# Expert blocks released in three phases instead of two, in a state-space and mixture-of-experts kernel

## What was changed

The blocks come in three phases: blocks 0 to 7 from the first four quads, blocks 8 to 15 from the first six, the others from all eight. The second table is made in four parts behind the residuals of blocks 0 to 3, the third behind those of blocks 4 to 7. TensorE's counts of quads 6 and 7 move behind the up products of blocks 0 and 1. The pause before a scatter keeps 512 columns for the first four quads and has 128 columns for the others. GpSimd stores blocks 0 to 3 between the scatters of the last quad, and stores of blocks 0 to 23 have a pause of 128 columns too.

```diff
-EARLY_QUADS = 5
-EARLY_BLOCKS = 12
+PHASE_QUADS = (4, 6, TILES // 4)
+PHASE_BLOCKS = (0, 8, 16)
+TABLES_READY = (1, 4, 12)
+PAUSE, SHORT_PAUSE, PAUSED_STORES = 512, 128, 24
...
# SyncE
-            for n in range(EARLY_QUADS):
+            for n in range(PHASE_QUADS[0]):
                 sp.wait_ge(s_sc[(n + A_BATCH) % BATCH], 64)
             for n in range(4):
                 load_slots(n, rows[n])
             for g in range(4, BLOCKS, 4):
-                if g == EARLY_BLOCKS:
-                    sp.wait_ge(s_be2, 2)
-                    sp.wait_ge(s_first, 2)
-                    for n in range(EARLY_QUADS, QUADS):
+                if g in PHASE_BLOCKS:
+                    phase = PHASE_BLOCKS.index(g)
+                    sp.wait_ge(s_be2, TABLES_READY[phase])
+                    sp.wait_ge(s_first, phase + 1)
+                    for n in range(PHASE_QUADS[phase - 1], PHASE_QUADS[phase]):
                         sp.wait_ge(s_sc[(n + A_BATCH) % BATCH], 64)
...
# GpSimd
+            def apart(columns):
+                pauses[0] += 1
+                nc.gpsimd.memset(pause[:, 0:columns], 0.0).then_inc(s_pause, 1)
+                pool.wait_ge(s_pause, pauses[0])
+            def quad_ready(n):
+                wait_apart(pool, s_pos, n + 1)
+                wait_apart(pool, s_x1, n + 1)
+            def dispatch(n, k):
+                batch = (n + A_BATCH) % BATCH
+                apart(PAUSE if n < PHASE_QUADS[0] else SHORT_PAUSE)
+                pool.indirect_dma_start(slots_dram, ...)
+            def store(n):
+                slot = n % OUT_RING
+                wait_apart(pool, s_f7, n + 1)
+                if n < PAUSED_STORES:
+                    apart(SHORT_PAUSE)
+                pool.indirect_dma_start(out_rows, ...)
...
-            for s in range(QUADS):
-                dispatch(s)
+            for n in range(QUADS - 1):
+                quad_ready(n)
+                for k in range(4):
+                    dispatch(n, k)
+            quad_ready(QUADS - 1)
+            for k in range(4):
+                store(k)
+                dispatch(QUADS - 1, k)
             pool.wait_ge(s_empties, 16)
-            for n in range(BLOCKS):
+            for n in range(4, BLOCKS):
+                store(n)
...
# ScalarE
-            act.wait_ge(s_be2, 3)
             with act.Fori(2, turns) as t:
+                act.wait_ge(s_be2, t + 1)
                 hidden_turn(t, DEEP, True)
...
# VectorE
-                if s - 1 == EARLY_QUADS:
-                    blocks_by_expert(EARLY_QUADS, 0)
...
+                if s - 1 == PHASE_QUADS[1]:
+                    dve.wait_ge(s_pl, PHASE_QUADS[1] * 4)
+                    done(nc.vector.tensor_copy(six_quads, free_row))
+                if s - 1 == PHASE_QUADS[0]:
+                    blocks_by_expert(0)
...
                     moments(new)
-                    if new == 0:
-                        blocks_by_expert(QUADS, EARLY_BLOCKS)
...
+                    part, which = new % 4, new // 4 + 1
+                    if which < len(PHASE_BLOCKS):
+                        (blocks_by_expert, experts_of_blocks, rows_of_kinds, rows_of_blocks)[part](which)
...
# TensorE
-                if s != 2:
+                if s != 2 and s != QUADS:
                     count(s)
...
-            count(QUADS + 1)
             transpose_slots(0, 0)
             transpose_slots(0, 1)
             up(0, 0)
+            count(QUADS)
+            transpose_slots(0, 2)
+            up(0, 1)
+            count(QUADS + 1)
             pe.wait_ge(s_ew, 32)
             pe.wait_ge(s_be2, 1)
             pe.wait_ge(s_sq, QUADS * 4)
             pe.wait_ge(s_x1, QUADS)
-            transpose_slots(0, 2)
-            up(0, 1)
             pe.wait_ge(s_pl, QUADS * 4)
             with pe.Fori(0, BLOCKS // ROWS_RING) as r:
-                pe.wait_ge(s_be2, r + 1)
                 for m in range(ROWS_RING):
                     transpose_slots(r, m + 3)
                     up(r, m + 2)
                     if m % 4 == 0:
+                        pe.wait_ge(s_be2, (r * 3 + 1, r * 5 + 1, r * 4 + 4)[m // 4])
                         experts = table_values(pe, bexp, r * ROWS_RING + m, EXPERTS - 1)
                     down(r, m, experts)
```

More of the change, by code:

```diff
@@ L40 @@
 MANY = 1000.0
-EARLY_QUADS = 5
-EARLY_BLOCKS = 12
-assert EARLY_BLOCKS <= 4 * EARLY_QUADS - (EXPERTS - 1) and EARLY_BLOCKS % 4 == 0
+PHASE_QUADS = (4, 6, TILES // 4)
+PHASE_BLOCKS = (0, 8, 16)
+TABLES_READY = (1, 4, 12)
+assert all(end <= 4 * quads - (EXPERTS - 1) and end % 4 == 0 for quads, end in zip(PHASE_QUADS, PHASE_BLOCKS[1:]))
 QUADS = TILES // 4
+PAUSE, SHORT_PAUSE, PAUSED_STORES = 512, 128, 24
 ROW = DM + 4
@@ L67 @@
 X1_RING = 8
-assert EARLY_BLOCKS == ROWS_RING and BLOCKS == 3 * ROWS_RING + 3
+assert BLOCKS == 3 * ROWS_RING + 3
 def wait_past(engine, semaphore, count):
@@ L165, in build @@
         empty_at = RW[:, 2440:2441].bitcast(U32)
-        pause = RW[:, 2560:3072]
+        pause = RW[:, 2560:2560 + PAUSE]
         X1 = TR[:, 0:4 * X1_RING * ROW].rearrange("p (s k c) -> p s k c", s=X1_RING, k=4)
@@ L191, in build @@
         cnt = late(400, 6 * KINDS).rearrange("p (i e) -> p i e", e=KINDS)
+        six_quads = late(460, EXPERTS)
         erow = EN[:, 2192:2200]
@@ L543, in _ @@
                     group_tables(r, k)
[L546 to L559, removed]
+            pauses = [0]
+            def apart(columns):
[8 more added lines that the diff above has]
+                apart(PAUSE if n < PHASE_QUADS[0] else SHORT_PAUSE)
+                pool.indirect_dma_start(slots_dram, bass.IndirectOffsetOnAxis(pos[:, batch, k:k + 1], 0),
+                                        X1[:, batch, k, :], None).then_inc(s_sc[batch], 16)
+            def store(n):
[3 more added lines that the diff above has]
+                    apart(SHORT_PAUSE)
+                pool.indirect_dma_start(
+                    out_rows, bass.IndirectOffsetOnAxis(XS[:, n % ROWS_RING, TOKEN_COL:TOKEN_COL + 1].bitcast(U32), 0),
+                    F[:, slot, :], None, bounds_check=TOKENS - 1, oob_is_err=False).then_inc(s_out[slot], 16)
             nc.gpsimd.memset(before, 0.0).then_inc(s_cconst, 1)
@@ L583, in _ @@
                 .then_inc(s_empties, 16)
-            for s in range(QUADS):
-                dispatch(s)
-            pool.wait_ge(s_empties, 16)
-            for n in range(BLOCKS):
[L590 to L594, removed]
+            for n in range(QUADS - 1):
[6 more added lines that the diff above has]
+                dispatch(QUADS - 1, k)
+            pool.wait_ge(s_empties, 16)
+            for n in range(4, BLOCKS):
+                store(n)
         @block.scalar
@@ L1128, in kinds_of, with blocks_by_expert @@
                         passed[:, 0:count, :], begun[:, 0:count, :], block_rows[:, 0:count, :])
-            def blocks_by_expert(quads, at):
+            def blocks_by_expert(phase):
+                at, quads, last = PHASE_BLOCKS[phase], PHASE_QUADS[phase], phase == len(PHASE_BLOCKS) - 1
                 if at:
[L1132 to L1135, removed]
+                    new = c(0)[:, 0:EXPERTS] if phase > 1 else taken
+                    done(ts(new, c(3)[:, 0:EXPERTS], -1.0, float(at - PHASE_BLOCKS[phase - 1]), ALU.mult, ALU.add))
+                    done(stt(new, new, 0.0, blocks, ALU.max, ALU.min))
+                    if phase > 1:
+                        done(tt(taken, taken, new, ALU.add))
+                if phase != 1:
+                    dve.wait_ge(s_pl, quads * 4)
+                done(stt(blocks, six_quads if phase == 1 else free_row, 1.0 / P, full_from[:, 1 if last else 0, :], ALU.mult, ALU.subtract))
                 done(ts(blocks, blocks, MAGIC, MAGIC, ALU.add, ALU.subtract))
@@ L1139, in blocks_by_expert, with ends, experts_of_blocks @@
                 done(nc.vector.tensor_tensor_scan(c(2), ones[:, 0:1].to_broadcast([P, KINDS]), c(1), 0.0, ALU.mult, ALU.add))
-            def experts_of_blocks(at, end):
+            def ends(phase):
+                return PHASE_BLOCKS[phase], PHASE_BLOCKS[phase + 1] if phase + 1 < len(PHASE_BLOCKS) else BLOCKS + 1
+            def experts_of_blocks(phase):
+                at, end = ends(phase)
                 count, each_kind, each_block, over, under, rows = kinds_of(at, end)
@@ L1146, in experts_of_blocks, with rows_of_kinds @@
                 done(nc.vector.tensor_reduce(bexpf[:, 0:count], over, AX.X, ALU.add))
-                ts(bexp[:, at:end], bexpf[:, 0:count], EXPERTS - 1.0, None, ALU.min).then_inc(s_be2, 2 if at else 1)
+                ts(bexp[:, at:end], bexpf[:, 0:count], EXPERTS - 1.0, None, ALU.min)\
+                    .then_inc(s_be2, TABLES_READY[phase] - (TABLES_READY[phase - 1] if phase else 0))
                 if at:
                     done(tt(c(4), c(3), c(5), ALU.subtract))
-            def rows_of_kinds(at, end):
+            def rows_of_kinds(phase):
+                at, end = ends(phase)
```

(24 more changed lines are left out.)

## The computation

```python
x = layernorm(x + mixer(x))                      # (8, 512, 128)
top = argmax(x @ gate_w.T + gate_b + expert_bias)
for e in range(8):                               # 128 -> 512 -> 128
    h = relu(x @ w1[e] + b1[e])
    out += (top == e) * (h @ w2[e] + b2[e])
x = layernorm(x + out)
```

## Where the time went without the edit

| | |
|---|---|
| time, median of 3 | 278.45 us |
| the profiled execution's own time | 276.62 us, span 274.9 us |
| busy: PE, PEld, DVE, ACT, POOL | 87%, 79%, 64%, 69%, 53% |
| granted TensorE clock, 170 to 180 us / 180 to 190 us / 190 to 200 us | 0.66 / 0.50 / 0.98 |
| a scatter of 128 rows on GpSimd (L558), mean, and the memset ahead of it (L556) | 0.967 us, 0.539 us |
| the store of a block (L592), mean | 0.987 us |
| VectorE makes the first table (L1135 to L1162) | 166.12 to 169.54 us |
| TensorE waits for the rows of a block (L1435), in all | 6.9 us, twice, longest 6.7 us |

### Profiler output for the unedited kernel

One profiled execution on the slowest core, in us unless ns is written; L12 is line 12 of the kernel. 1 busy time (PEld: TensorE's weight loads), 2 busy tenths in 40 slices (PEclk: granted clock), 3 DMA queues, 4 the chain that ended last, 5 costly groups with the idle time before them and its releaser, 6 DMA issues.

```text
span 274.9 us, 8858 instructions
## 1 busy us (share of the span) xinstructions
PE 240.4 (87%) x2757; PEld 216.5 (79%) x2758; DVE 175.4 (64%) x555; ACT 189.0 (69%) x526; POOL 144.6 (53%) x184
## 2 busy tenths in 40 slices
PE   4799999999997899999889996229988999999970
PEld 1588888888886678888679996219878999999970
DVE  1789993999626455555544778701885665756772
ACT  3979999929699688888456665005747676677750
POOL 6000000300019899999408888888864554455555
PEclk9999999999999999999999999656999999999995
DMA  6649777600199999999382313335746676775510
GB/s 223 187 125 364 288 276 275 264 0 0 41 317 306 309 301 271 327 315 312 92 353 73 113 42 92 130 81 154 226 134 186 204 207 183 206 211 182 170 32 6
DMA packets 54267, 52.06 MB, mean 189 GB/s; under 512 B 4415, under 2 KB 42817, under 8 KB 54114
## 3 DMA queue, kind: packets, MB, share of 16 engines
q1 hardware_dynamic: 51506, 46.65, 55.6%
q0 software_dynamic: 2304, 4.34, 4.5%
q10 hardware_dynamic: 432, 0.79, 0.8%
HBM read 38.14 MB, written 14.07 MB: 190 GB/s over the span
## 4 chain that ended last, share of the span: by engine, by line
PE 45%; ACT 18%; DVE 14%; POOL 12%; issue 7%; DMA 3%; ACTq 0%; SPq 0%; DVEq 0%; POOLq 0%
PE banks L1443 12%; PE banks L1453 11%; PE banks L1336 7%; POOL dispatched_rows L558 7%; ACT BR L649 4%; PE banks L1346 4%; POOL RE L556 4%; PE banks L1350 4%; ACT Z L628 2%; PE banks L1323 2%; ACT RE L639 2%; ACT CR L612 2%; DVE CR L965 2%; DVE BR L876 2%; DVE BR L878 2%
## 5 line engine op out<-in xcount | busy, mean ns | idle before, releaser
L1265 PE MATMUL banks<-Wx,XT 128*128 128x256 f32 x256 | 62.3, 388 | 1.4 <-DVE Wx L849 1.4
L509 POOL TENSOR_TENSOR Wx<-BR,RE 128x384 f32 (+1 forms) x32 | 47.7, 1540 | 27.8 <-PE banks L1265 26.2
L786 ACT ACTIVATE Z<-banks,BR 128x128 f32<-128x128 f32 x156 | 44.8, 374 | 18.9 <-PE banks L1443 16.1
L1265 PEld LDWEIGHTS banks<-Wx,XT 128*128 128x128 f32 x256 | 49.6, 194 | 10.1 <-DVE Wx L849 3.0
L592 POOL DMA_INDIRECT out<-X x39 | 38.5, 987 | 32.9 <-DVE X L1211 17.4
L1443 PE MATMUL banks<-Z 128*128 128x128 f32 x312 | 44.3, 288 | 1.5 <-issue 1.5
L1453 PE MATMUL banks<-BR,Z 128*128 x312 | 41.3, 276 | 1.8 <-issue 1.2
L1443 PEld LDWEIGHTS banks<-Z 128*128 128x128 f32 x312 | 40.4, 202 | 2.3 <-issue 1.9
L1453 PEld LDWEIGHTS banks<-BR,Z 128*128 128x128 f32 x312 | 37.9, 192 | 2.3 <-issue 2.3
L558 POOL DMA_INDIRECT dispatched_rows<-TR,CR x32 | 31.0, 967 | 8.9 <-POOL RE L556 8.9
L1194 DVE TENSOR_TENSOR X<-banks,X 128x128 f32<-128x128 f32 x39 | 11.3, 290 | 22.2 <-PE banks L1453 19.0
(11 more groups left out here) (216 smaller groups left out, 476.1 us busy)
## 6 DMA issues: line engine op xcount, KB each, us to landing
TR<-kernel_rows SPq DMA_DIRECT2D x32, 512.0 KB, 6.4
Z<-w SPq DMA_DIRECT2D x39, 256.0 KB
dispatched_rows<-TR SPq DMA_DIRECT2D x3, 2310.0 KB, 8.6
X<-dispatched_rows SPq DMA_DIRECT2D x39, 66.0 KB
XT<-hidden_t SPq DMA_DIRECT2D x10, 256.0 KB, 3.8
RE<-decay_and_turns SPq DMA_DIRECT2D x2, 1024.0 KB, 7.1
BR<-w SPq DMA_DIRECT2D x1, 2048.0 KB, 8.2
dispatched_rows<-TR SPq DMA_DIRECT2D x1, 1848.0 KB, 7.7
```

The source lines that it names most:

```text
L509: nc.gpsimd.tensor_tensor(BC[:, k, 0:LAGS, :].rearrange("p m (s r n) -> p (m s) r n", s=STRIPS, r=2), Btab[:, :, :, :, :, one].rearrange(" ...
L786: last = nc.scalar.activation(HT[:, j, c * P:c * P + P], bank[UP_BANKS[j]][:, c * P:c * P + P], ACT.Relu, bias=B1[:, bass.ds(experts[j] * ...
L1265: last = mm(bank[X_BANKS[k]][:, j * CHAN:(j + 1) * CHAN], XT[:, slot, at:at + CHUNK], Wx[:, tap, :], start=(tap == 0), stop=(tap == TAPS - 1))
```

## A guess before measuring

TensorE was taken to bound the changed stretch. A 5.5 us wait at block 8 less 3.6 us gained at the start made 1.9 us net, plus perhaps 1 us of half clock: 281.2 us, range 276.0 to 286.0 us.

## On the chip

Change in run time: +1.7%.

The changed kernel takes 283.87 us, median of 10 runs (281.60 to 285.35), beside 279.21 us for the kernel before (10 runs): a ratio of 1.0173, 95% interval 1.0128 to 1.0217. It is slower by 1.7%. The profiled execution took 283.66 us, with a span of 281.9 us against 274.9 us.

A forecast was written before the change was run, and what follows sets the result against it.

The forecast's parts named there:

- Slower, by the stand at block 8: Before block 8: rows wait for VectorE's second table until 201 us, TensorE wants them at 195.5 us and stands 5.5 us.
- Half clock behind the stand: TensorE just after its wait at block 8: perhaps 1 us lost to running at half clock.
- The start: Loop start: first transposition 7.1 us earlier, but quad 6 and 7 counts hold the loop; first down product gains 3.6 us.
- The strongest way to the other side: Loop start: quad 7 doesn't hold it, 7 us kept against 5.5 us of waiting, time 276.9 us; faster had chance 0.25.
- Gaps of the kernel before: TensorE from first down product to last residual before the change: 1.94 us on each of 39 blocks, with hardly a gap.

## Review

### Why the prediction was right, and which term it missed

The main cause of the slower time is the wait for the second table at block 8. VectorE makes that table in four parts behind the residuals of blocks 0 to 3, and TensorE wants block 8 as soon as the down product of block 4 is done. The wait put alone into the kernel before made it 1.6% slower (ratio 1.0156, interval 1.0086 to 1.0226), and taking it alone out of the changed kernel, by making the table while VectorE is idle, brought the ratio from 1.0173 to 0.9992.

- **Slower, by the stand at block 8: right in mechanism and size.** The forecast had the table ready at 198 us, the rows at 201 us and TensorE standing for 5.5 us. The table came at 200.3 us, the rows at 203.0 us, and TensorE stood for 5.22 us.
- **Half clock behind the stand: right, but too small.** The forecast had 1 us. The clock fell to 0.50, and the turn behind the stand took 3.68 us instead of 1.90 us: 1.8 us.
- **The start: 3.6 us forecast, 2.0 us measured.** That the counts of quads 6 and 7, now behind up products, hold the loop was right: with them put back (in a kernel without the stand and the pauses) the first down product came 6.3 us behind the first transposition instead of 10.8 us. But the fourth quad's last scatter started 0.5 us later than before the change (172.70 against 172.16 us), and at half clock the up product and the down product at the loop's start took 2.03 and 1.83 us.
- **The strongest way to the other side was wrong in its premise.** It had the time 1.5 us below the kernel before if the start kept its 7 us against the stand. The first down product kept only 2.0 us of them. And with the early start, no stand and no pauses the ratio was 1.0019 (0.9955 to 1.0084): no gain of the start is to be seen in the time. In that trace TensorE's signals come up to 4.6 us behind the recorded ends of its products near blocks 5 to 8, and VectorE and ScalarE wait for them. What held TensorE there is open.
- **Gaps of the kernel before, taken as nothing.** The forecast had TensorE run with hardly a gap before the change. It had waits of 1.19 and 0.96 us behind block 9 that the changed kernel almost lacks, and between blocks 9 and 18 the changed kernel won 2.1 us back.
- **The missing term: the pauses ahead of the stores.** The forecast didn't price them. A paused store comes every 2.0 us against 1.9 us for a block of TensorE, and rows are loaded into a slot only when its store has landed. Put alone into the kernel before, the pauses made it 1.0% slower (1.0103, 1.0039 to 1.0166). In the changed kernel their share isn't settled: without them it stood at 1.0125 (1.0011 to 1.0240) against 1.0173, and once the stand was out, taking them out as well brought nothing (1.0019 against 0.9992).

So the forecast of 281.2 us, 1.0% above the kernel before, had the direction and the main cause, and was short of the measured 1.7%. That it came this near is in part luck: at block 9 the profiled execution was 4.8 us behind where the forecast's terms make 2.9 us, and two things that weren't in the sum, 2.1 us won back and 4.3 us lost again, came after. The two costs by themselves, 1.6% and 1.0%, make 2.6%; whether the missing 0.9% is the earlier start, an overlap of the two or the width of the intervals, no run tells apart. One reading was off without consequence: the forecast took the residual at 266.18 us in the kernel before for the last; it is that of block 37, and block 38's starts at 267.60 us.

### What to carry to other kernels

When work is released earlier, look at what its second portion waits for: a smaller first portion makes the next decision due sooner. Here the second table stayed behind block 3. Before the change it was finished at 203.2 us for block 12, which was transposed at 208.99 us; after it, at 200.3 us for block 8, which TensorE was ready for at 197.8 us. Make such a table where its engine is idle, here the 4.9 us ahead of the first residual of the changed kernel (in brackets):

```profile
190.94 0.29 DVE L1227 TENSOR_TENSOR X<-banks,X 128x128 f32<-128x128 f32 x1 [4.90 <-PE banks L1481]
```

And before anything is added to a loop that runs beside the bounding engine, compare the new period of the loop with the period of that engine: in the kernel before, 2.0 against 1.9 us was enough to cost 1%.

### What the runs showed of the hardware that was not expected

- GpSimd started a scatter 0.28 us behind its pause, but a store of a block 0.79 to 0.81 us behind a memset of the same size (0.24 us). A store without a pause followed the one ahead of it by 0.30 us at the least, so a pause cost about 0.7 us, three times its memset.
- A stand of 5.22 us cost TensorE a further 1.8 us at the lower clock, and a stand of 2.13 us, in the kernel before with pauses, was followed by a down product of 1.86 us (granted clock 0.56 from 260 to 262 us).
- VectorE stood 7.82 us ahead of the first residual, and 3.38 us ahead of that of block 5, in two kernels without the stand at block 8, the recorded ends of the down products that it needs lying 5.5 and 4.7 us back. The rows name no releaser, but both stands end within 0.1 us of the semaphore event of that product (191.79 and 206.19 us). A modelled end of a product can thus lie microseconds ahead of its signal: where an engine seems to wait for work long done, look at the events before calling it idle for no reason.
